# Two unused gaps in SBUF ahead of the weights and the layer buffers

**Profiler page.** How to read it: one execution, slowest core, us unless ns; L and a number is a source line. 1 busy time by engine, 2 the same in 40 slices (tenths; PEclk the granted TensorE clock), 3 DMA queues, 4 the chain that set the end, 5 groups by cost and what they waited for, 6 DMA issues and landing times.

```text
span 1772.3 us, 40026 instructions
## 1 busy us (share of the span) xinstructions
PE 1502.3 (85%) x12004; PEld 1384.6 (78%) x12004; DVE 1340.1 (76%) x2828; ACT 763.7 (43%) x1307; POOL 1243.9 (70%) x1257
## 2 busy tenths in 40 slices
PE   4587587767766876777799999999999999999996
PEld 4576476666666766666799999999999999999996
DVE  7567576657675666674678888888889888888886
ACT  3000000000000000000566777777787888888885
POOL 7777777777777777774677776667666676666661
PEclk9789898989988887999899999999999999999998
DMA  6556556556565565564798888888888887888871
GB/s 201 160 170 191 158 175 182 167 170 184 168 178 175 176 185 161 177 186 136 237 283 258 259 268 252 270 253 265 250 266 259 252 263 246 257 248 257 247 233 52
DMA packets 200741, 375.46 MB, mean 212 GB/s; under 512 B 71458, under 2 KB 91503, under 8 KB 200659
## 3 DMA queue, kind: packets, MB, share of 16 engines
q0 software_dynamic: 80000, 245.84, 46.3%
q1 hardware_dynamic: 104232, 112.86, 20.4%
q10 hardware_dynamic: 16426, 15.82, 3.2%
HBM read 324.82 MB, written 49.56 MB: 211 GB/s over the span
## 4 chain that ended last, share of the span: by engine, by line
PE 38%; POOL 30%; issue 16%; DVE 8%; DMA 4%; ACT 3%; DVEq 1%; POOLq 0%; SPq 0%; ACTq 0%
POOL x_rows L494 29%; PE bank L950 6%; PE bank L952 6%; PE bank L918 6%; PE bank L951 6%; PE bank L936 5%; DMA x_rows<-in_x,src_slot 2%; PE bank L889 2%; PE bank L811 2%; DVE msg L1322 2%; PE bank L925 1%; PE bank L924 1%; DVE edge_r L1246 1%; DVE h_lo L1344 1%; ACT L684 1%
## 5 line engine op out<-in xcount | busy, mean ns | idle before, releaser
L509 POOL DMA_INDIRECT rows<-node_table,src_slot x625 | 616.1, 986 | 299.3 <-issue 174.8
L494 POOL DMA_INDIRECT x_rows<-in_x,src_slot x625 | 624.9, 1000 | 192.7 <-issue 188.6
L811 PE MATMUL bank<-whot,x_rows 128*128 128x128 f32 x2500 | 370.6, 314 | 224.2 <-DMA x_rows<-in_x,src_slot 193.0
L811 PEld LDWEIGHTS bank<-whot,x_rows 128*128 128x128 f32 x2500 | 351.9, 226 | 253.3 <-issue 173.8
L950 PE MATMUL bank<-w_hi,h_hi 128*128 128x256 f32 x1250 | 349.0, 279 | 6.9 <-ACT bank L689 6.9
L952 PE MATMUL bank<-w_hi,h_lo 128*128 128x256 f32 x1250 | 347.2, 278 | 0.0
L951 PE MATMUL bank<-w_lo,h_hi 128*128 128x256 f32 x1250 | 346.9, 277 | 0.0
L950 PEld LDWEIGHTS bank<-w_hi,h_hi 128*128 128x128 f32 x1250 | 234.8, 188 | 10.0 <-issue 9.9
L1344 DVE SCALAR_TENSOR_TENSOR h_lo<-bank,h_hi 128x512 fp32r<-128x512 f32 x313 | 214.1, 684 | 33.1 <-ACT h_hi L675 30.9
L1322 DVE TENSOR_TENSOR msg<-rows,bank 128x512 f32<-128x512 f32 x313 | 212.0, 677 | 33.4 <-PE bank L889 30.9
L952 PEld LDWEIGHTS bank<-w_hi,h_lo 128*128 128x128 f32 x1250 | 234.9, 188 | 0.0
(11 more groups left out here) (107 smaller groups left out, 2329.1 us busy)
## 6 DMA issues: line engine op xcount, KB each, us to landing
edge_gates<-z_s SPq DMA_DIRECT2D x150, 256.0 KB
z_s<-edge_gates SPq DMA_DIRECT2D x150, 256.0 KB, 4.4
edge_f<-in_edge_T SPq DMA_DIRECT2D x125, 160.0 KB
x_rows<-in_x,src_slot POOLq DMA_INDIRECT x625
rows<-node_table,src_slot POOLq DMA_INDIRECT x625, 5.0
e_f<-in_edge_spilled_T SPq DMA_DIRECT2D x150, 64.0 KB
node_table<-table_s ACTq DMA_DIRECT2D x20, 250.0 KB
src_slot<-in_src SPq DMA_DIRECT2D x250, 2.5 KB
```

The lines of the kernel that those rows point to most:

```text
L494: pool.indirect_dma_start(out=x_rows[:, q * GROUP + j, :], out_offset=None, in_=x, in_offset=bass.IndirectOffsetOnAxis(ap=src_slot[:, q, j ...
L509: pool.indirect_dma_start(out=rows[:, at, :], out_offset=None, in_=h_table, in_offset=bass.IndirectOffsetOnAxis(ap=src_slot[:, four, j:j + ...
L811: last = pe.matmul(bank[5 + slot][:, c * NB * WIN:(c + 1) * NB * WIN], x_rows[:, q * GROUP + j, c * P:(c + 1) * P], whot[:, slot, j, :, :] ...
```

**Old kernel.**

- median of 3 runs: 1778.51 us (1775.48 to 1778.78)
- the profiled execution's own time: 1774.13 us
- its span: 1772.3 us
- TensorE busy: 1502.3 us (85%)
- VectorE busy: 1340.1 us (76%)
- GpSimd busy: 1243.9 us (70%)
- ScalarE busy: 763.7 us (43%)
- bytes moved by DMA: 375.46 MB, mean 212 GB/s

**Task.**

```python
# layer 0: messages by relation type
W = einsum('rb,bio->rio', comp, basis)            # 8 relations from 4 bases
H = einsum('ni,rio->nro', x, W)
agg = segment_sum(H[src, etypes], dst, N)
x = layernorm(x + agg + x @ loop_weight + bias_param)
# layer 1: gated messages
ei = concatenate([x[src], edge_attr], -1)         # 256 + 64
core = maximum(ei @ W1 + b1, 0) @ W2 + b2
gate = sigmoid(ei @ Wg + bg)
out = segment_sum(gate * core, dst, N) + x
out = layernorm(out) * gamma + beta
x = layernorm(x + out)
```

**Patch.** Two tensors are declared that nothing reads or writes. Each takes room in all 128 partitions: 24 floats (96 bytes) ahead of `wx`, and 16 floats (64 bytes) ahead of `sumT0`. Everything declared between them moves by 96 bytes, everything behind the second by 160 bytes. No instruction, wait or transfer is added or removed.

```diff
         comp_T = sb("comp_T", [P, NB, NR])
         bias0_row = sb("bias0_row", [1, D])
         ones_f = sb("ones_f", [1, P])
+        line_gap = sb("line_gap", [P, 24])
         wx = sb("wx", [P, C, 2 * D])
         bx_bc = sb("bx_bc", [P, 2 * D])
...
         eps = sb("eps", [P, 1])

+        line_gap2 = sb("line_gap2", [P, 16])
         ctx0 = ExitStack()
         with ctx0:
             def sb0(name, shape, dt=F32):
                 return ctx0.enter_context(nc.sbuf_tensor(name, shape, dt))

             sumT0 = sb0("sumT0", [P, KB, NPAD])
             x_rows = sb0("x_rows", [P, RING0 * GROUP, D])
```

**Outcome.** The edit cost 0.71% of the run time.

The kernel with both gaps takes 1791.04 us (median of 5 runs, 1786.89 to 1792.33) against 1778.51 us (5 runs, 1774.47 to 1779.74): the ratio is 1.0071, 95% interval 1.0052 to 1.0090. It is slower by 12.5 us. Its profiled execution took 1791.04 us, that of the kernel before 1774.13 us, a low one of its kind, so the two traces differ by 4 us more than the medians do.

A forecast was written before the change was run, and what follows sets the result against it. The prediction took GpSimd's issue of gathers to bound layer 0 and TensorE layer 1. It summed 1778.5 - 3 = about 1776 us, with at most 1 or 2 us more from layer 1 not subtracted; range 1764 to 1785 us.

The forecast's parts named there:

- layer 1 is bound by TensorE: Layer 1: TensorE is the limit, 438.02 of 440 us busy at full clock, with DMA at 0.85.
- no work leaves the path: Whole kernel: the change only moves addresses; only the length of an instruction or of a transfer can change.
- layer 0's floor: Layer 0, GpSimd's gathers: 625 x 1.25 = 781 us of descriptor work that doesn't see where the rows land.
- The 3 us: Layer 0: aligned landing takes a tenth off the 31 us in disturbed gathers, a gain of 3 us.
- The term of layer 1: Layer 1: TensorE streams without gaps, so quicker DMA writes or VectorE reads bring back at most 1 or 2 us.
- one per cent of layer 1: Layer 1, the opposite surprise: TensorE reads aligned operands faster, one per cent of 880 us is 9 us, giving 1768 us.
- The way to the other side: Layer 0: colliding rows lengthen the mean gather to 1020 ns, 12.5 us, giving 1791 us; slower by over 0.2%: 0.16.

**Why the prediction missed.**

**The main cause.** The kernel with both gaps takes 1791.04 us, that before 1778.51. The gap ahead of the layer buffers moves the stationary operands of layer 1's second products (`h_hi`, `h_lo`) so that their start addresses, modulo 128 bytes, are the same as those of the weights `w2_hi` and `w2_lo` that stream past them as the moving operand; before, the two lay 64 bytes apart. TensorE loads the next stationary operand while it streams the present moving one (loads busy 415 us and matmuls 438 us of the same 440), and at distance 0, the same place modulo 128, the step from one of these matmuls to the next is 119.8 ns in the mean instead of 115.3. TensorE is the limit of layer 1, so this lengthens it: from 897.6 to 908.0 us between the first and the last load of `h_hi`, most of the 12.5 us by which the medians differ. What shows it: with the 64 bytes ahead of the layer buffers alone the kernel took 1790.31 us (ratio 1.0079, interval 1.0058 to 1.0101), with the 96 bytes ahead of the weights alone 1778.74 us (1.0020, 1.0006 to 1.0034), and with 128 bytes ahead of the buffers 1777.89 us (1.0008, 0.9993 to 1.0022). And when the same turns were repeated at the end of the kernel, with no other engine at work, the second products stepped at 113.8 to 115.5 ns at distance 64 and at 118.8 ns at distance 0. The place of the stationary operand by itself would sort most of these kernels just as well (at 64 and 96 fast, at 0 and 32 slow). Two runs speak against it: with the stationary operands left at 0 and `w2_lo`, with what lies behind it up to the layer buffers, 64 bytes off, half of the loss was gone (1784.56 us); and in 880 added matmuls of one shape four places of the moving operand, with the stationary one left at 96, gave 117.8, 118.7, 120.0 and 118.7 ns.

**What was right.** That layer 1 is bound by TensorE: it is 438.86 of 440 us busy after the change, too. That no work leaves the path and only the length of an instruction can change. That layer 0's floor, 625 gathers by GpSimd at 1.25 us from start to start, doesn't see where the rows land: GpSimd started 323 instructions after and 324 before in the same 420 us. The 3 us that the forecast of 1776 us took off, for rows that land at a multiple of 128 bytes, were an assumed tenth and didn't come. The mean gather went from 1000 to 1008 ns in the profiled run, but it was 1002 ns with the 64 bytes ahead of the layer buffers alone, which has the whole loss, 1006 ns with the gap of 128 bytes, which has none that can be measured, and 1007 and 1009 ns in two runs that leave these buffers where they were before.

**The step that failed.** The term of layer 1. From "the engine streams without gaps" the prediction went to "quicker DMA writes or VectorE reads find nothing to shorten", and so to at most 1 or 2 us of gain there. It looked at what TensorE waits for and took the length of its own instructions as given; measured, layer 1 became 10.4 us longer. An engine without gaps is the very place where a longer step costs time: the steps of the 3750 second products came to 16.8 us more, of which 7.1 came back at the transposes. The way in was named, one per cent of layer 1 or 9 us by TensorE reading its operands at another speed; only the sign that was considered was the good one, and it was set aside as a surprise. Its direction was wrong, and since the one per cent was assumed and not worked out from a row, that its size is near is luck.

**The way to the other side.** A slower kernel got a chance of 0.16 and was put at 1791 us, which is what came, by another road: gathers lengthened to 1020 ns in the mean by collisions of rows that start at a multiple of 128. They measured 1008 ns, within the spread of the runs (1000 to 1009 ns in the traces in which these buffers keep their place modulo 128 bytes). That the figure agrees is chance.

**What the profile could have told.** The trace of the kernel before already held two kinds of turn: in one the eleven steps between its twelve second products take 1.25 us and in the next 1.29 us, with the same instructions. That an instruction of fixed work has two lengths says that something other than the work sets it. Which way a shift of addresses would push it couldn't be read there.

**Against the Trainium skill.** The Trainium skill, page "TensorE: Matmul & The Clock Gate", section "Step-by-step: what each phase is for", says that TensorE has two independent read ports to SBUF and that loading the next tile's weights takes no read bandwidth from the running matmul. For these products (fp32r, the type of the split operands) the runs don't show the load and the running matmul independent of each other: with everything else silent and the granted clock at 1.00, only the place of the stationary operand against the moving one was changed, and the mean step went from 113.8 to 115.5 up to 118.8 ns. The measurement decides here; whether read bandwidth is what is lost, no run shows.

**What stays open.** The distance isn't the whole rule. With the 96 bytes ahead of the weights alone it is that of before, and still the share of steps up to 115 ns fell from 56% to 28%, for about 2 us. In 880 matmuls of one shape the distances 32 and 96 were slow as well (120.0 and 118.7 ns, against 117.8 at 64), and two pairs of slices with the same residues, 128 bytes apart, stepped at 118.7 and 119.9 ns. When `w2_lo` was put 64 bytes off, half of the loss went, spread over all three products instead of the one that reads it. The silent turns were one execution and show 3.3 to 5.0 ns where the kernel shows 4.5, so a small share of other engines isn't excluded. What inside TensorE or SBUF makes the two reads meet was not measured.

**What to carry to other kernels.**

Where TensorE has no gaps, look at the step from start to start of one kind of matmul, not only at what it waits for: two lengths of the same instruction are time that a layout can win or lose. The place of a buffer for itself, at a multiple of 128 bytes or not, mattered little here; where the stationary operand lay against the moving one was worth 0.7% of the kernel, at no instruction's cost. So when a buffer is added ahead of such operands, or one changes its size, the steps should be compared again, since a shift of 64 bytes is enough.

**What had not been expected of the hardware.**

- The steps of the 256-column fp32r second products come in a few kinds: at distance 64 a whole turn of twelve keeps near one length, 113 or 118 ns in the median; at distance 0 single steps range from 112 to 124 ns and a turn's median is 119 or 120, with the granted clock at 1.00 and no other engine busy. At distance 64 turns of 113 and 118 alternated in three blocks, and nine of ten turns were at 113 in the fourth.
- The length carries over to neighbours. In the silent turns the edge products had the same operands in all blocks. Yet their steps, without the first of each turn, came to 118.6 ns in the mean in the fifth block, whose second products had been moved to distance 0, to 117.5 ns in the third and the sixth, and to 114.6 ns in the fourth, nine of whose ten turns were at 113.
- The fp32 transposes of `rows`, a buffer that moved by the same 160 bytes, were not touched: a median of 272 ns before and 273 ns after.
